# Image-token part of the second attention layer recast (GpSimd for units 8 to 13, TensorE for units 14 and 15), with idle products and a new dealing of projections at the start

## The diff under test

- After the projections of unit 0 (`prepare(0)`), and before the first maxima, TensorE gets 30 products of 128x128 by 128x512 whose result nobody reads.
- `FIRST` deals the 111 products of unit 1's projections as nine times 9 and then 30, where it was eight times 12, then 8 and 7. In the steps (0, 0) and (1, 0) all maxima come behind the projections' first pieces.
- Units 8 to 13: GpSimd makes the four image products and adds them up itself (three more operations of 128x640, spread over the steps 2 to 5); VectorE adds one sum to `O`. The output product moves one step later.
- Units 14 and 15: the weights of the image softmax (80 rows after a transpose) and a block-diagonal form of the image values, multiplied by the output weights, are fed to TensorE as one more product into the output's sum. The four products and additions over 128x640 are gone there. Unit 15 is no longer cut in two parts: one softmax of all 20 heads, while the text part is transposed and multiplied.
- The image tokens in step (1, 3) get twelve more products of 32 columns (a transposed projection of the values) and their split into high and low parts; a mask of 128x60 is loaded.

```diff
-FIRST = (12, 12, 12, 12, 12, 12, 12, 12, 8, 7)
+FIRST = (9, 9, 9, 9, 9, 9, 9, 9, 9, 30)
+LATE_MAX = ((0, 0), (1, 0))
...
+    elif (u, j) in LATE_MAX:
+        out += scores + weigh
+        rest = heads
...
-    if u > B:
+    if u > B and folded(u - 1):
         if j == 1:
-            out += [("soft", u - 1, 0)]
+            out += [("soft", u - 1)]
         if j == 2:
-            out += [("shares", u - 1, 0), ("mix", u - 1, 0, 0)]
+            out += [("shares", u - 1)]
+        out += [("mix", u - 1, n) for n in {2: (0,), 3: (1, 2), 4: (3, 4), 5: (5, 6)}.get(j, ())]
+        if j == 6:
+            out += [("add", u - 1)]
+        if j == 7:
+            out += [("ot", u - 1, 0), ("ot", u - 1, 1)]
+        if j in (8, 9):
+            out += [("op", u - 1, (8, 9).index(j))]
+    elif u > B:
+        if j == 1:
+            out += [("soft", u - 1)]
+        if j == 2:
+            out += [("shares", u - 1), ("ot", u - 1, 0)]
         if j == 3:
-            out += [("mix", u - 1, 0, 1), ("mix", u - 1, 0, 2), ("add", u - 1, 0, 0)]
+            out += [("ot", u - 1, 1), ("wt", u - 1), ("bd", u - 1)]
         if j == 4:
-            out += [("mix", u - 1, 0, 3), ("add", u - 1, 0, 1), ("add", u - 1, 0, 2)]
-        if j == 5:
-            out += [("add", u - 1, 0, 3)]
-        if j == 6:
-            out += [("ot", u - 1, 0), ("ot", u - 1, 1)]
-        if j in (7, 8):
-            out += [("op", u - 1, j - 7)]
+            out += [("mb", u - 1)]
+        if j in (5, 6):
+            out += [("op", u - 1, j - 5)]
...
+            def image_weights_back(u):
+                bank = take("wt", u)
+                pe.wait_ge(dv_wt, u - B + 1)
+                for sc in range(2):
+                    made = nc.tensor.transpose(bank[0:H * NIP, sc * 128:sc * 128 + 128],
+                                               w4[:, sc, :, :].rearrange("p h n -> p (h n)"), ident[:, :])
...
-                        made = mm(bank[0:M, n * S:n * S + S], l, r, start=(k == 0), stop=(k == len(pairs) - 1))
+                        made = mm(bank[0:M, n * S:n * S + S], l, r, start=(k == 0), stop=(k == len(pairs) - 1 and u != U - 2))
+                    if u == U - 2:
+                        made = mm(bank[0:M, n * S:n * S + S], Mb[:, m * 128:m * 128 + M], wT[:, :], start=False, stop=True)
...
+            def last_image(u):
+                pe.wait_ge(ac_wt, closing_no(u))
+                pe.wait_ge(ac_mb, closing_no(u))
+                for m in range(KC):
+                    mm(bank_of["op", u, m][0:CHUNK[m], 0:S], Mb[:, m * 128:m * 128 + CHUNK[m]], wT[:, :],
+                       start=False, stop=True).then_inc(pe_op, 1)
...
+            def repeat(n):
+
+                bank = take("idle", n)
+                for _ in range(n):
+                    mm(bank[:, :], wki[:, 0, 0, 0:128], wki[:, 0, 1:3, 0:256], start=True, stop=True)
+                give(bank)
 
             for _ in prepare(0):
                 pass
+            repeat(30)
...
-            for part in range(2):
                 attention_back(U - 1, part)
-                last_output(U - 1, part)
+            last_output(U - 1)
+            image_weights_back(U - 1)
+            last_image(U - 1)
...
+            def image_values(u):
+                b = u % B
...
+                for v, dst in ((vhi, bdh), (vlo, bdl)):
+                    for k in range(KC):
+                        K = CHUNK[k]
+                        made = tt(dst[0:K, k], v[0:K, k, None, NIP * b:NIP * b + NIP].bitcast(F32).to_broadcast([K, H, NIP]),
+                                  hmask[0:K, k, :, None].to_broadcast([K, H, NIP]), MUL)
...
+            def image_step(u, n):
+
+                heads = lambda a: a.rearrange("p c (h d) -> p c h d", d=D)
+                k, token = u - B, (n + 1) // 2
+                at = 0 if n == 0 else 1
+                po.wait_ge(dv_wt, k + 1)
...
+                if n in (0, 1, 3, 5):
+                    tt(heads(TI[:, at]), w4[:, :, :, token:token + 1].to_broadcast([128, 2, H, D]),
+                       heads(VB[:, token, None, :].to_broadcast([128, 2, C])), MUL).then_inc(po_q, 1)
+                else:
+                    tt(TI[:, 0], TI[:, 0], TI[:, 1], ADD).then_inc(po_mix if n == 6 else po_q, 1)
```

More of the change, by code:

```diff
@@ L63, in norms_no, with folded, closing_no @@
     return 2 * (u - B) + list(norm_parts(u)).index(g) + 1
[L66 to L89, removed]
+def folded(u):
+    return B <= u < U - 2
+def closing_no(u):
+    return u - (U - 2) + 1
 def thirds(n):
@@ L153, in plan @@
         out += [("ip",)]
[L154 to L159, removed]
+    if (u, j) == (U - 1, 7):
+        out += [("bd", u)]
+    if (u, j) == (U - 1, 8):
+        out += [("mb", u)]
     if u + 3 < U and j == (8 if u >= 0 else NP - 1):
@@ L240, in build @@
         ST = sb("ST", [128, 2, H, 6])
-        cip = sb("cip", [128, EC, B * NIP])
-        csq = sb("csq", [128, EC, B * NIP])
+        cs = sb("cs", [128, 2 * EC * B * NIP])
+        cip, csq = (cs[:, 128 * i:128 * i + 128].rearrange("p (k n) -> p k n", n=B * NIP) for i in range(2))
         kip = sb("kip", [128, KC, B * NIP])
-        VB = sb("VB", [128, NIP, C])
+        vhi, vlo = (cs[:, 96 * i:96 * i + 96].bitcast(F32R).rearrange("p (k n) -> p k n", n=B * NIP) for i in range(2))
+        hmask = cs[:, 192:192 + KC * H].rearrange("p (k h) -> p k h", h=H)
+        VB_all = sb("VB", [128, NIP * C])
+        VB = VB_all[:, :].rearrange("p (n c) -> p n c", c=C)
         invip = sb("invip", [128, B * NIP])
         nrm = sb("nrm", [128, B * NIP])
+        bdh, bdl = (VB_all[:, 240 * i:240 * i + 240].bitcast(F32R).rearrange("p (k h n) -> p k h n", k=KC, h=H) for i in range(2))
+        Mb = VX_all[0:H * NIP, 2 * C:3 * C]
+        wT = VX_all[0:H * NIP, 3 * C:3 * C + S]
         e2 = sb("e2", [128, 2, H])
@@ L344, in freed @@
                     pe.wait_ge(dv_y, 2 * (a - B * NP) + what[2] + 1)
+                elif kind == "idle":
+                    pass
                 elif kind == "nt":
@@ L567, in last_output @@
                 for m in range(KC):
[L568 to L574, removed]
-            def image_tokens():
[L577 to L591, removed]
@@ new lines, in last_output @@
+                    bank = take("op", u, m)
+                    pe.wait_ge(ac_ot, 2 * u + 2)
+                    pe.wait_ge(dv_ot, 2 * u + 2)
+                    for k, (l, r) in enumerate(pairs320(wo, 128 * m, CHUNK[m], ahi, alo)):
+                        mm(bank[0:CHUNK[m], 0:S], l, r, start=(k == 0), stop=False)
+            def last_image(u):
+                pe.wait_ge(ac_wt, closing_no(u))
+                pe.wait_ge(ac_mb, closing_no(u))
+                for m in range(KC):
+                    mm(bank_of["op", u, m][0:CHUNK[m], 0:S], Mb[:, m * 128:m * 128 + CHUNK[m]], wT[:, :],
+                       start=False, stop=True).then_inc(pe_op, 1)
@@ new lines, in image_values @@
+            def image_values(u):
+                bank = take("mb", u)
+                pe.wait_ge(dv_bd, closing_no(u))
+                pe.wait_ge(lo_w["o1"], 1)
+                pairs = []
+                for k in range(KC):
+                    h_, l_ = (v[:, k].rearrange("p h n -> p (h n)") for v in (bdh, bdl))
+                    pairs += [(h_, wo[:, 0, k, :]), (h_, wo[:, 1, k, :]), (l_, wo[:, 0, k, :])]
+                for _ in chain(bank[0:H * NIP, 0:C], pairs, pe_mb):
+                    pass
+                give(bank)
@@ new lines, in image_tokens @@
+            def image_tokens():
+                for i, w in enumerate((wki1, wvi1)):
+                    bank = take("ip", i)
+                    pe.wait_ge(l_w["ip1"], 32)
+                    pe.wait_ge(l_w["const"], 16 * 6)
+                    for m in range(KC):
+                        M = CHUNK[m]
+                        for k in range(EC):
+                            made = mm(bank[0:M, 32 * m:32 * m + 32], w[:, k, m * 128:m * 128 + M], cip[:, k, :],
+                                      start=(k == 0), stop=(k == EC - 1))
+                    made.then_inc(pe_ip, 1)
+                    give(bank)
@@ L597, in image_tokens @@
                 give(bank)
+                bank = take("ip", 3)
+                for k in range(EC):
+                    made = mm(bank[0:B * NIP, 0:C], cip[:, k, :], wvi1[:, k, :], start=(k == 0), stop=(k == EC - 1))
+                made.then_inc(pe_ip, 1)
+                give(bank)
+            def repeat(n):
+                bank = take("idle", n)
+                for _ in range(n):
+                    mm(bank[:, :], wki[:, 0, 0, 0:128], wki[:, 0, 1:3, 0:256], start=True, stop=True)
+                give(bank)
             for _ in prepare(0):
                 pass
+            repeat(30)
             for u in range(-1, U):
@@ L815, in attention_back, with image_weights @@
                 ac.wait_ge(pe_op, 2 * u)
-                ks = chunks_back(u, part)
-                if ks == (0, 1):
+                if part == 0:
```

(92 more changed lines are left out.)

161 lines of the change are left out of this document (73 added, 88 removed).

## What the kernel has to compute

```python
text_out = einsum('bhst,bhtd->bhsd', probs_t, v_t)            # text part
attn_scores = einsum('bhsd,bhnd->bhsn', q, k_ip) * attn_scale # 4 image tokens
qsem = _l2norm(einsum('bhst,bte->bhse', probs_t, text_ehs))
sem = einsum('bhse,bne->bhsn', qsem, _l2norm(ip_ehs))
probs_ip = softmax(attn_scores + SEM_SCALE * sem) * spatial_mask[None, None, :, None]
ip_out = einsum('bhsn,bhnd->bhsd', probs_ip, v_ip)
out = (text_out + ip_out) @ W_out + b_out + residual
```

## Baseline

| | |
|---|---|
| median of 3 runs | 841.76 us (840.23 to 843.2) |
| profiled execution: time, span | 841.76 us, 840.0 us |
| TensorE busy, whole span | 773.8 us (92%) |
| VectorE busy | 594.3 us (71%) |
| ScalarE busy | 424.1 us (50%) |
| GpSimd busy | 379.6 us (45%) |
| TensorE busy, 440 to 720 us (mostly units 8 to 13) | 274.7 of 280 us |
| GpSimd busy, 440 to 720 us | 192.1 of 280 us |
| TensorE busy, 720 to 800 us | 64.0 of 80 us |
| VectorE busy, 720 to 800 us | 60.0 of 80 us |
| TensorE busy, 800 to 840 us | 23.3 of 40 us, at a granted clock of 0.93, then 0.56 of full speed |

### Its profile

One profiled execution on the slowest core, in us unless ns is written; L12 is line 12 of the kernel. 1 busy time (PEld: TensorE's weight loads), 2 busy tenths in 40 slices (PEclk: granted clock), 3 DMA queues, 4 the chain that ended last, 5 costly groups with the idle time before them and its releaser, 6 DMA issues.

```text
span 840.0 us, 17139 instructions
## 1 busy us (share of the span) xinstructions
PE 773.8 (92%) x6304; PEld 626.1 (75%) x6304; DVE 594.3 (71%) x1571; ACT 424.1 (50%) x907; POOL 379.6 (45%) x283
## 2 busy tenths in 40 slices
PE   5679899999999999999999999999999999887774
PEld 5678688888888877877877777878777777654452
DVE  4357355757577576858679689698796895976784
ACT  5234535464636565565455564654655645444420
POOL 6421112020202031225587577676865776758561
PEclk9799999999999999999999999999999999999795
DMA  8865734665637463744263173351541533110010
GB/s 257 224 181 150 185 107 120 200 161 152 171 101 217 118 197 90 205 106 139 67 159 114 47 183 98 78 169 52 134 131 44 142 98 80 30 47 20 30 34 16
DMA packets 103171, 101.94 MB, mean 121 GB/s; under 512 B 10152, under 2 KB 102064, under 8 KB 103088
## 3 DMA queue, kind: packets, MB, share of 16 engines
q1 hardware_dynamic: 101552, 99.54, 42.7%
q10 hardware_dynamic: 1536, 1.31, 0.5%
HBM read 62.93 MB, written 36.74 MB: 119 GB/s over the span
## 4 chain that ended last, share of the span: by engine, by line
PE 68%; DVE 16%; issue 6%; DMA 4%; ACT 3%; POOL 1%; SPq 1%; ACTq 0%; DVEq 0%; POOLq 0%
PE pB L374 20%; PE pB L490 11%; PE pB L453 7%; PE pB L476 7%; PE pB L560 5%; DVE m_sb L987 4%; PE pPV L512 4%; PE pPV L522 4%; PE pPV L517 3%; PE pB L531 3%; PE pPV L508 2%; DVE Y L1002 2%; DVE O L1081 2%; DMA KP<-k0d 1%; PE pB L545 1%
## 5 line engine op out<-in xcount | busy, mean ns | idle before, releaser
L1221 POOL TENSOR_TENSOR Y<-P,wv 128x512 f32<-128x512 f32 x120 | 157.2, 1325 | 146.2 <-ACT P L803 146.1
L1002 DVE TENSOR_TENSOR Y<-pB,Y 128x512 f32<-128x512 f32 x160 | 107.9, 683 | 58.1 <-PE pB L490 49.9
L453 PE MATMUL pB<-KP,QP 96*128 96x256 f32 x640 | 131.0, 289 | 11.9 <-DMA KP<-k0d 10.3
L453 PEld LDWEIGHTS pB<-KP,QP 96*128 96x128 f32 x640 | 108.3, 193 | 24.8 <-DMA KP<-k0d 6.8
L476 PE MATMUL pB<-QP,KP 100*128 100x512 f32 x320 | 111.8, 427 | 9.8 <-DMA QP<-mhi 4.5
L987 DVE TENSOR_REDUCE m_sb<-pB 128x2 f32<-128x504 f32 x160 | 107.6, 674 | 9.6 <-PE pB L453 8.7
L1198 POOL TENSOR_TENSOR klo<-xin,khi 128x256 fp32r<-128x256 f32 x18 | 13.2, 756 | 217.2 <-ACT khi L714 217.2
L803 ACT ACTIVATE P<-pB 128x512 f32<-128x512 f32 x160 | 86.5, 596 | 43.5 <-PE pB L476 33.7
L803 ACT ACTIVATE P<-pB,ln 128x512 f32<-128x512 f32 x160 | 101.3, 693 | 0.0
L793 ACT ACTIVATE wv<-pB 128x512 fp32r<-128x512 f32 x120 | 66.9, 592 | 65.1 <-PE pB L476 64.8
L714 ACT ACTIVATE Vs<-pPV 128x512 f32<-128x512 f32 (+1 forms) x80 | 39.4, 493 | 118.9 <-PE pPV L512 72.5
(11 more groups left out here) (159 smaller groups left out, 1698.2 us busy)
## 6 DMA issues: line engine op xcount, KB each, us to landing
QP<-q0d SPq DMA_DIRECT2D x64, 192.0 KB, 4.0
KP<-k0d SPq DMA_DIRECT2D x64, 192.0 KB, 4.2
c_sb<-in_cT SPq DMA_DIRECT2D x16, 512.0 KB, 4.9
q0d<-qhi SPq DMA_DIRECT2D x32, 256.0 KB, 2.5
k0d<-khi SPq DMA_DIRECT2D x30, 256.0 KB, 2.5
VB<-vipd SPq DMA_DIRECT2D x8, 640.0 KB, 3.6
q0d<-qlo SPq DMA_DIRECT2D x16, 256.0 KB, 2.7
k0d<-klo SPq DMA_DIRECT2D x15, 256.0 KB, 2.6
```

The source lines that it names most:

```text
L453: made = mm(bank[:, sc * S:sc * S + S], QP[i][0:KROWS, j, a, sc * 128:sc * 128 + 128], KP[i][0:KROWS, j, :], start=True, stop=True)
L1002: tt(Y[:, p, dst, :], bank_of["gp", q, dst][:, :], Y[:, p, dst, :], MUL).then_inc(dv_y, 1)
L1221: tt(Y[:, p, ch, :], P[:, p, ch, :], PH[q % HR][ch].bitcast(F32), SUB).then_inc(po_y, 1)
```

## A guess before measuring

The prediction took TensorE to bound most of the span, with gains only where it waits or runs slowly. Its terms summed to -20, about 822 us, put at 823 for overlapping terms; range 813 to 834 us.

## Measured

The kernel now needs 2.6% less time.

The kernel after takes 819.52 us (median; 817.02 to 821.88) against 841.0 us before (839.1 to 843.2). The ratio is 0.9743, with a 95% interval from 0.9701 to 0.9786. The profiled executions have spans of 840.0 and 816.3 us, 23.7 us apart.

What follows compares the result with a forecast made beforehand.

Steps and rivals of the forecast that it cites:

- start, without the twelve products: Start of the kernel: idle products -3, held-back projections -4, late keys of unit 1 +1.5, late maxima -1 us.
- twelve further image-token products: Image-token block near the start: twelve more small products on TensorE cost plus 1 us.
- units 8 to 13: Middle units: VectorE loses three additions per unit, GpSimd gains three of about 1.3 us and has room: minus 1 us.
- unit 15: Unit 15: unit 14's four products and additions leave VectorE, where TensorE waits behind them for Y: minus 6 us.
- tail: Softmax to first final addition: 13.0 us becomes some 5.5 us of small operations and three products: minus 7.5 us.
- the strongest other way: GpSimd's Y late in six units, start's gain eaten by unit 1's keys, tail partly left: 845 us; chance of slower 0.04.
- The dealing and the late maxima: Start: held-back projections cover the shift-row wait, -4; unit 1's keys late, +1.5; maxima hide DMA wait near 95 us, -1.
- The idle products: Start: 30 idle products fill the first-key wait; at the upper clock the following 6.2 us take about 3.1: minus 3.

## Afterwards

### Why the forecast of the time was right, and four of its steps were not

The forecast was 823 us, in a range from 813 to 834 us, as the sum of terms that came to -20. The measured time is 819.5 us, 21.5 us below the 841.0 us of the kernel before. The direction and the size are right. Step by step, errors of up to 5 us cancelled, and that is luck. By stretches of the two profiled executions, which lie 23.7 us apart:

| term | forecast | measured |
|---|---|---|
| start, without the twelve products | -6.5 | -5.9 |
| twelve further image-token products | +1 | +6.2 |
| units 8 to 13 | -1 | -4.3 |
| unit 14 | none | -2.8 |
| unit 15 | -6 | -10.7 |
| tail | -7.5 | -6.2 |

Two words are used below. A unit's shift rows are the small transposes of its row maxima, made in step 7 of the unit before, and serve as marks in the traces. Y are the products of 128x512 that VectorE makes for each pair of heads and that TensorE needs for its value products.

**Main cause.** What made the kernel faster is that the image part of the last two units, with its long products and additions on VectorE, is now done by TensorE and in one part. In these units there are no projections to keep TensorE busy while it waits for VectorE. With this part of the change alone (and the softmax in its old order) the stretch behind unit 14's shift rows took 129.8 us against 146.3 us, 16.5 us less: 1.5 us in unit 14, 7.9 us in unit 15 and 7.1 us in the tail. TensorE's waits for Y in this stretch fell from 12.4 to 5.2 us there, and to 1.9 us with the whole change; VectorE's busy time in unit 15 fell from 42.8 to 29.1 and 29.3 us. The kernel as a whole gained less in that run, 832.1 us (ratio 0.9883, 0.9847 to 0.9918), since the part brings its own twelve products at the start. The other gains are the new start (826.4 us without it) and, in the units 8 to 13, the additions handed to GpSimd.

**Unit 15: forecast -6, measured -10.7.** The reason given, that four products and four additions of unit 14 leave VectorE while TensorE waits behind it, is right as far as it goes. With those eight operations shrunk to one head in the kernel before, unit 15 went from 55.8 to 49.6 us: 6.2 us, the very number. The step missed the other 4.5 us. Unit 15 was cut in two parts (12 and 8 heads), and the first part's own softmax, products and additions ran within its last two groups of heads. In the trace before, TensorE waited 3.0 us for Y there behind them (0.5 us after), and 1.6 us for ScalarE, which had waited for the first part's softmax (nothing after). This reading is from the waits; no run left the first part's work out alone. The gain of dropping the cut was counted in the tail alone. Some of the 10.7 us also came from elsewhere: with only the last two units' part of the change unit 15 took 47.9 us, and the 45.1 to 46.3 us of four traces came only with the rest of the change.

**Tail: forecast -7.5, measured -6.2.** The forecast took 13.0 us as the way from the softmax's product behind the last norms (824.02 us) to the first final addition. The row that it took, at 837.02 us, is the last of three final additions; the first started at 834.96 us, 10.9 us behind the product. After, the first and the last start 6.2 and 7.1 us behind it (806.19, 812.40, 813.33 us), where 5.5 us had been worked out. So from like to like the way became 4.7 and 5.9 us shorter, not 7.5. One thing was not in the sum: the text part's 24 output products take 4.6 us, 3.4 us of them at a granted clock of 0.50, and end 1.2 us behind the softmax's last operation, so that the products of the image part wait for them. That is the clock of this execution. In four other kernels with the same tail the clock stayed at 1.00 until the last products, the softmax set the time, and the tail took 12.7 us in place of 13.6, 7.1 us less than before.

**Units 8 to 13: forecast -1, measured -4.3 up to unit 14's shift rows.** From unit 10's shift rows on each unit went from about 55.9 to 55.1 us, and TensorE's idle time in it from 0.7 to 0.1 us. The worry behind the strongest other way, that GpSimd has more than 5 us of work in steps of 4 us and makes Y late, did not come true. GpSimd's three additions took 1.57 us each and nobody in the steady units waited for them. And the additions of unit 13's image part fall into unit 14, which has no projections beside it and for which the sum had no term (measured -2.8): the group of heads in which most of them stood took 12.3 us, with VectorE busy for 10.4 us and a granted clock of 0.86, and takes 7.8 us after, at 1.00. The additions are not all of that, for with only the last two units' part of the change, where they still stood there but the clock did not fall, it took 10.6 us. Some of that is given back two groups later, where the output product now stands (9.3 us in place of 7.4 us). With the old start in both kernels, handing the additions to GpSimd (each kernel with its own order of the softmax) made the way from unit 9's shift rows to the end 401.9 us in place of 408.2 us, and the kernel 826.4 us in place of 832.1 us. So the term is about -6 with what it does in the units 14 and 15, not -1.

**Start: forecast -5.5 in all, measured +0.3 up to unit 9's shift rows.** Two terms hide in this. All kernels make the same products of TensorE before the image-token block, the 30 idle ones aside. Up to the block the kernel after is 5.9 us earlier (110.5 against 116.4 us), where -6.5 had been forecast; from there to unit 9's shift rows it is 6.2 us slower (304.8 against 298.6 us), where +1 had been forecast.

The size of the gain ahead of the block is uncertain: the block began at 113.8 to 119.2 us in five traces with the old start and at 110.5 to 112.5 us in three with the new dealing. With all of the start undone the kernel took 826.4 us, 6.8 us more by the medians, 5 us by the ratios. The dealing and the late maxima were put at -4 + 1.5 - 1 = -3.5, and their mechanism is in the traces: the two waits for DMA, for the shift rows and for the next keys near 100 us, were 4.6 and 4.4 us with the start undone and are 2.7 and 1.9 us. The two edits were not run apart.

The idle products were put at -3. They do what was forecast at the place: the granted clock between 28 and 39 us is 1.00 in place of about 0.50, and unit 0's shift rows come 3.6 us earlier than without them. But this was taken for a gain of the whole kernel. Without the idle products the kernel took 818.9 us (one execution), within the scatter of the kernel with them. The lead went in the next waits: with them TensorE waited 2.7 us for the shift rows' DMA, without them 1.5 us, and for the keys near 100 us 1.9 against 0.8 us. It was 3.6 us ahead of the first of these waits, 2.5 us behind it, 1.4 us behind the second, and 0.4 us at unit 3's shift rows.

The twelve further image-token products were the term most in error. The block they stand in took 11.4 us in place of 5.7 us. They cost more than their number says, for two reasons. They are products of two fp32 operands that each stand in the trace as two records, so that 48 records take 4.9 us where 24 took 2.5 us, even at the upper clock. And the granted clock fell to 0.50 in the block, for 6.8 us, in each of the five traces that have them. Taken out of the kernel after, they gave back 4.4 us between the block's first product and unit 9's shift rows, and that kernel took 815.0 us (one execution). On the clock the Trainium skill, "TensorE: Matmul & The Clock Gate", section "What's actually happening", says that a gate sets TensorE's clock by how busy TensorE has been of late. The start of the trace agrees: the clock falls to 0.50 in the 6.6 us wait and does not when idle products fill it. The row of busy time alone would not have told the fall in the block: TensorE counts as busy in every window from 110 to 122 us, and the granted clock falls all the same.

What stays open is why the clock fell for 3.4 us in the block of the kernel after without the twelve products (7.4 us long), and not in that of the kernel before (5.7 us long).

### What to carry to other kernels

Price an edit by the stage that it touches: a microsecond of VectorE was worth about one microsecond of the kernel in the unit without background work (5.6 us of VectorE less, 6.2 us shorter), and about a third of that in the units that had projections between the waits (2.2 us of VectorE less, 0.75 us shorter). When a stage is restructured, list every operation that leaves it, not only those that the edit is named after. A gain ahead of a DMA round trip can be lost in the waits behind it (here 3.6 us became 0.4 us); so look for it again one or two waits later before it is entered in the sum. And cut two traces where the same work has been done in both: a net of +0.3 us was a gain of 5.9 us and a loss of 6.2 us.

### What the runs showed of the hardware

VectorE's operations on two SBUF operands take much longer when they start beside one of GpSimd's long operations. The addition of 128x640 has a median of 814 ns over its six executions in the kernel after, and takes 1908 ns in the one that starts 70 ns behind an operation of GpSimd's:

```profile
741.27 1.30 POOL L1280 TENSOR_TENSOR Y<-P,wv 128x512 f32<-128x512 f32 x1
741.34 1.91 DVE L1124 TENSOR_TENSOR O<-O,VX 128x640 f32<-128x640 f32 x1 [0.84 <-POOL VX L1296]
```

The kernel before shows it more often: of the twenty additions of 128x640 in units 9 to 13 ten ran beside operations of GpSimd over 128x512 or 128x640 and took 2.0 us each, and the other ten took 0.81 us; a median of 817 ns hides this. It goes the other way too. In the kernel before the addition that started at 731.60 us, 0.09 us ahead of a product of GpSimd, took 0.82 us, and that product took 1.93 us in place of 1.34 us. So in these rows the one that starts second is held up. GpSimd's small `rn` operation (128x8, 1.89 us) held up nothing: an addition of 128x384 beside it took 558 ns, as alone.

The softmax's first product (128x160) takes 1.40 us inside unit 15 and 0.33 us in the tail, where GpSimd has nothing left to do. VectorE's product for Y, with one operand in PSUM, takes 669 to 694 ns in both kernels, beside GpSimd as well as alone. The Trainium skill, "GPSIMD Engine Reference", section "1. Specifications", says that GpSimd shares its SBUF interfaces with VectorE and that VectorE's instructions with two SBUF inputs contend with it; these rows agree.
